# Second layers of three experts in plain float32, two of them weighted ahead, in a fused linear attention and mixture-of-experts kernel

### What is the reference?

```python
# x: (4, 1024, 128) float32; 16 heads of 8; 8 experts, top 2, hidden width 256
def attention(x, wq, wk, wv, wo, bo):
    q, k, v = [split_heads(x @ w.T) for w in (wq, wk, wv)]
    qf, kf = elu(q) + 1, elu(k) + 1
    denom = sum(qf * sum(kf, -2), -1) + 1e-6
    return merge_heads(qf @ (kf^T v) / denom) @ wo.T + bo

def moe(x, router_w, w1, b1, w2, b2):
    logits = einsum('th,eh->te', x, router_w)
    top, idx = top_k(logits, 2)
    combine = zeros(T, E).at[t, idx].add(softmax(top))
    hmid = gelu(einsum('th,efh->etf', x, w1) + b1)     # exact gelu
    y = einsum('etf,ehf->eth', hmid, w2) + b2
    return einsum('eth,te->th', y, combine)

x = x + attention(layernorm(x), ...)
x = x + moe(layernorm(x), ...)
```

### Which lines change?

The second layers of experts 0, 6 and 7 are done whole: one gelu instead of two, and one plain float32 matmul a chunk instead of three fp32r ones. Experts 6 and 7 (AHEAD_WEIGHED) are weighed ahead, and their products are summed in PSUM in two banks of half the tokens each; their output biases are joined to the weighed outputs of experts 3 and 2. Splitting of w2 covers experts 1 to 5 only, in parts of one, two and two experts. The lower parts of chunks (2, 1) and (3, 1) go from GpSimd to VectorE. The transpose of the combine weights comes after the first chunk of expert 3's hidden products. The fourth tile's second normalisation goes from ScalarE to VectorE, the second half's upper and lower parts come after the four maxima of the routing, and the routing's scratch is in SBUF instead of PSUM. The combine weights come by four loads, of experts 0, 1-2, 6-7 and 3-5.

```diff
@@ -41,12 +43,18 @@
     ROUTER, B1, B2 = 0, E, E + E * FC
     SMALLS = B2 + E
     AHEAD = 3
-    COMBINE_AT = 2
     W_PARTS = 4
     WARM = 6
 
-    LO_ON_POOL = [(2, 1), (3, 1), (4, 1), (5, 1)]
+    LO_ON_POOL = [(4, 1), (5, 1)]
     WX = P + E
+    AHEAD_WEIGHED = [6, 7]
+    WHOLE = [0] + AHEAD_WEIGHED
+    SPLIT = [e for e in range(E) if e not in WHOLE]
+
+    BIAS_JOINS = {6: 3, 7: 2}
+
+    W2_PARTS = [(1, 2), (2, 4), (4, 6)]
 
     with ExitStack() as ctx:
         def sb(name, shape, dt=F32):
@@ -121,15 +129,17 @@
         gap2 = sb("gap2", [P, OWN, E])
         gaps = sb("gaps", [P, OWN, E])
         tanh_gaps = sb("tanh_gaps", [P, OWN, E])
+        scratch = sb("scratch", [P, 6, OWN, E])
         combine = sb("combine", [P, E, OWN])
         combineT = sb("combineT", [E * OWN, P])
 
 
         hidden = sb("hidden", [P, len(LO_ON_POOL), HW])
-        hidden_hi = sb("hidden_hi", [P, E, FC, HW], F32R)
-        hidden_lo = sb("hidden_lo", [P, E, FC, HW], F32R)
+        hidden_whole = sb("hidden_whole", [P, len(WHOLE), FC, HW])
+        hidden_hi = sb("hidden_hi", [P, len(SPLIT), FC, HW], F32R)
+        hidden_lo = sb("hidden_lo", [P, len(SPLIT), FC, HW], F32R)
         combine_all = sb("combine_all", [P, E, HW])
-        weighted_y = sb("weighted_y", [P, E - 1, HW])
+        weighted_y = sb("weighted_y", [P, E - len(AHEAD_WEIGHED), HW])
         acc = sb("acc", [P, HW])
         combine_dram = nc.dram_tensor("combine_dram", [E * OWN, P], F32, kind="Internal").ap()
 
@@ -137,6 +147,7 @@
         center = center_router[:, 0:D]
         wo_sb = smalls_sb[:, SMALLS:SMALLS + D]
         woT_sb = w_attn_sb[:, 2 * D:3 * D]
+        top8, at_least, above, gap1, key8, chosen = [scratch[:, n, :, :] for n in range(6)]
         wqc, wvc = wqvc[:, 0:D], wqvc[:, D:2 * D]
 
 
@@ -150,16 +161,15 @@
         w_x1_ps, w_x1T_ps = bank[1][:, D:D + WX], bank[2][:, 0:D]
         x1_ps, x1T_ps = [bank[b][:, 0:WX] for b in (5, 0, 6, 3)], bank[4]
         xn2T_ps = [bank[7][:, 0:2 * P], bank[7][:, 2 * P:4 * P]]
-        scratch = bank[7][:, 0:6 * OWN * E].rearrange("p (n j e) -> p n j e", j=OWN, e=E)
-        top8, at_least, above, gap1, key8, chosen = [scratch[:, n] for n in range(6)]
         combT_ps = bank[7][0:E * OWN, 0:P]
         h_ps = [[bank[1], bank[2]], [bank[5], bank[0]], [bank[6], bank[3]]]
 
         h0_ps = [[bank[1 + h][:, 2 * c * P:2 * (c + 1) * P] for c in range(FC)] for h in range(2)]
         LAST = E - 1
-        OUTPUTS = [(e, slice(0, HW)) for e in range(E - 1)]
-        OUTPUTS += [(E - 1, slice(h * HW // 2, (h + 1) * HW // 2)) for h in range(2)]
-        y_ps = [bank[b] for b in (4, 7, 4, 7, 4, 7, 6, 3, 1)]
+        WEIGHED_AFTER = [e for e in range(E) if e not in AHEAD_WEIGHED]
+        y_ps = [bank[b] for b in (7, 4, 7, 4, 7, 4, 1)]
+
+        sum_ps = [bank[6], bank[3]]
 
         NAMES = """x_own_in x_other_in wk_in w_attn_in small_in w1_in w2_in
             unit_set one_set filled consts_set center_set ident_set masks_once masks_set
@@ -172,23 +182,32 @@
             xn2T_done xn2_hi_done xn2_lo_done logits_done
             route gaps_done tanh_done combine_done combT_ps_done combT_done comb_stored
             w1_lo_done w2_lo_done
-            h_done gelu_done hi_done hidden_weighed lo_dve lo_pool y_done weighed bias_base added  halves_first halves_second out_stored""".split()
+            h_done gelu_done hi_done hidden_weighed lo_dve lo_pool y_done weighed sum_done added  halves_first halves_second out_stored""".split()
         s = {n: sem(n) for n in NAMES}
         w1_hi_done = [sem(f"w1_hi_done{n}") for n in range(W_PARTS)]
-        w2_hi_done = [sem(f"w2_hi_done{n}") for n in range(W_PARTS)]
-        comb_in = [sem(f"comb_in{e}") for e in range(E)]
+        w2_hi_done = [sem(f"w2_hi_done{n}") for n in range(len(W2_PARTS))]
+
+        bias_base = {e: sem(f"bias_base{e}") for e in BIAS_JOINS.values()}
 
         pairs = [range(OWN // 2), range(OWN // 2, OWN)]
         halves = [range(OWN), range(OWN, TILES)]
         half_tiles = [slice(0, OWN), slice(OWN, TILES)]
         WP = WF // W_PARTS
         EXPERTS_PER_PART = E // W_PARTS
-        chunks = [(i, c) for i in range(E) for c in range(FC)]
-        LOADS = [0, 1, 2, LAST, 3, 4, 5, 6]
+        EXPERT = FC * P
+        split_chunks = [(i, c) for i in SPLIT for c in range(FC)]
+        LOADS = [(0, 1), (1, 3), (6, 8), (3, 6)]
+
+
+        load_in = [sem(f"comb_in{first}") for first, end in LOADS]
+        comb_in = [load_in[[a <= e < b for a, b in LOADS].index(True)] for e in range(E)]
 
         def part(n):
             return slice(n * WP, (n + 1) * WP)
 
+        def part2(n):
+            return slice(W2_PARTS[n][0] * EXPERT, W2_PARTS[n][1] * EXPERT)
+
         def cols(j, n=1):
             return slice(j * P, (j + n) * P)
 
@@ -196,7 +215,7 @@
             return slice((e * FC + c) * P, (e * FC + c + 1) * P)
 
         def nth(i, c, on_pool):
-            return sum(((k in LO_ON_POOL) == on_pool) for k in chunks if k <= (i, c))
+            return sum(((k in LO_ON_POOL) == on_pool) for k in split_chunks if k <= (i, c))
 
         def wait_lo(eng, i, c):
             on_pool = (i, c) in LO_ON_POOL
@@ -225,9 +244,9 @@
             sp.wait_ge(s["combT_done"], 1)
             sp.dma_start(combine_dram, combineT[:, :]).then_inc(s["comb_stored"], 16)
             sp.wait_ge(s["comb_stored"], 16)
-            for e in LOADS:
-                rows = combine_dram[e * OWN:(e + 1) * OWN, :].rearrange("(o j) p -> o (j p)", o=1)
-                sp.dma_start(combine_all[:, e, :], rows.broadcast_to([P, HW])).then_inc(comb_in[e], 16)
+            for n, (a, b) in enumerate(LOADS):
+                rows = combine_dram[a * OWN:b * OWN, :].rearrange("(o j) p -> o (j p)", o=1)
+                sp.dma_start(combine_all[:, a:b, :].rearrange("p e n -> p (e n)"), rows.broadcast_to([P, (b - a) * HW]))                    .then_inc(load_in[n], 16)
 
             for h, summed in enumerate(("halves_first", "halves_second")):
                 sp.wait_ge(s[summed], 1)
@@ -284,20 +303,19 @@
             pool.wait_ge(s["wk_in"], 16)
             g.tensor_scalar(x_boT[:, :], xT_sb[:, 0:HW], wk_sb[:, D:D + 1], None, ALU.add).then_inc(s["x_boT_done"], 1)
 
-            def lower_weights(whole, hi, lo, hi_done, lo_done, n):
-                pool.wait_ge(hi_done[n], 1)
-                g.tensor_tensor(lo[:, part(n)], whole[:, part(n)], hi[:, part(n)].bitcast(F32), ALU.subtract)\
-                    .then_inc(s[lo_done], 1)
+            def lower_weights(whole, hi, lo, hi_done, lo_done, t):
+                pool.wait_ge(hi_done, 1)
+                g.tensor_tensor(lo[:, t], whole[:, t], hi[:, t].bitcast(F32), ALU.subtract).then_inc(s[lo_done], 1)
 
             def split_w1(n, upper):
                 if upper:
                     upper_w1(pool, g.tensor_copy, n)
-                lower_weights(w1_sb, w1_hi, w1_lo, w1_hi_done, "w1_lo_done", n)
+                lower_weights(w1_sb, w1_hi, w1_lo, w1_hi_done[n], "w1_lo_done", part(n))
 
             def split_w2(n):
                 pool.wait_ge(s["w2_in"], 16)
-                g.tensor_copy(w2_hi[:, part(n)], w2_sb[:, part(n)]).then_inc(w2_hi_done[n], 1)
-                lower_weights(w2_sb, w2_hi, w2_lo, w2_hi_done, "w2_lo_done", n)
+                g.tensor_copy(w2_hi[:, part2(n)], w2_sb[:, part2(n)]).then_inc(w2_hi_done[n], 1)
+                lower_weights(w2_sb, w2_hi, w2_lo, w2_hi_done[n], "w2_lo_done", part2(n))
 
             split_w1(0, True)
             split_w1(1, True)
@@ -306,25 +324,22 @@
             split_w2(1)
             split_w1(3, True)
             split_w2(2)
-            split_w2(3)
 
             def lo(i, c):
                 pool.wait_ge(s["gelu_done"], i * FC + c + 1)
-                g.tensor_tensor(hidden_lo[:, i, c, :], hidden[:, LO_ON_POOL.index((i, c)), :], hidden_hi[:, i, c, :].bitcast(F32), ALU.subtract)\
-                    .then_inc(s["lo_pool"], 1)
+                g.tensor_tensor(hidden_lo[:, SPLIT.index(i), c, :], hidden[:, LO_ON_POOL.index((i, c)), :],
+                                hidden_hi[:, SPLIT.index(i), c, :].bitcast(F32), ALU.subtract).then_inc(s["lo_pool"], 1)
 
             def add(e):
                 pool.wait_ge(s["weighed"], e + 1)
                 pool.wait_ge(s["added"], e + 1)
                 g.tensor_tensor(acc[:, :], acc[:, :], weighted_y[:, e, :], ALU.add).then_inc(s["added"], 1)
 
-            lo(2, 1)
-            lo(3, 1)
             add(0)
             lo(4, 1)
             add(1)
             lo(5, 1)
-            for e in range(2, E - 2):
+            for e in range(2, 6):
                 add(e)
 
         @block.scalar
@@ -411,41 +426,39 @@
             act.wait_ge(s["xn2T_done"], 1)
             A.activation(xn2_hi[:, cols(0, 2)], xn2T_ps[0], ACT.Copy).then_inc(s["xn2_hi_done"], 1)
             scales2(1)
-            act.wait_ge(s["rstd2_done"], 2)
-            norm2(3)
             A.preload_act_table_set(GELU_TABLES)
 
-            def gelu(i, c):
```

(215 more changed lines are left out.)

### What does the profiler show before the change?

The page is one execution under the profiler, slowest core; times in us unless marked ns, Lnnn a source line. Parts: engine busy times, 40 slices in busy tenths (PEclk is TensorE's granted clock), DMA queues, the critical chain, the costliest instruction groups (busy, mean ns, idle before and its releaser), DMA issues.

```text
span 49.1 us, 796 instructions; the slowest of 8 cores (48.1 to 49.2 us)
## 1 busy us (share of the span) xinstructions
PE 42.0 (86%) x235; PEld 34.8 (71%) x235; DVE 32.0 (65%) x109; ACT 32.2 (65%) x71; POOL 34.6 (70%) x47
## 2 busy tenths in 40 slices
PE   1999989999999978999928999999999999968000
PEld 1899749999788943999814887887788778847000
DVE  2305984970056668769689750923799999996910
ACT  3600777563637885999999999999999944500000
POOL 1820069999999999999999509199999487487000
PEclk9999999999999999999999999999999999999999
DMA  0099898999500000000000025238996000000033
GB/s 0 22 278 284 131 192 227 293 360 380 247 7 13 0 0 0 0 0 7 0 0 13 8 87 158 102 122 295 292 375 243 25 13 0 0 0 0 7 112 102
DMA packets 2501, 5.40 MB, mean 110 GB/s; under 512 B 288, under 2 KB 960, under 8 KB 2240
## 3 DMA queue, kind: packets, MB, share of 16 engines
q1 hardware_dynamic: 2496, 5.34, 34.6%
HBM read 5.06 MB, written 0.28 MB: 109 GB/s over the span
## 4 chain that ended last, share of the span: by engine, by line
ACT 40%; PE 34%; DVE 9%; issue 4%; POOLq 3%; POOL 3%; DVEq 1%
ACT hidden_hi L421 15%; ACT bank L423 9%; PE bank L680 5%; ACT hidden L423 5%; PE bank L715 4%; PE bank L722 4%; ACT hidden_hi L430 3%; PE bank L694 3%; ACT bank L431 3%; POOLq L51 3%; POOL acc L319 3%; DVE bank L605 3%; PE bank L683 3%; ACT bank L445 2%; PE bank L758 2%
## 5 line engine op out<-in xcount | busy, mean ns | idle before, releaser
L289 POOL TENSOR_TENSOR w_lo<-w_sb,w_hi 128x512 fp32r<-128x512 f32 x8 | 10.2, 1278 | 0.6
L421 ACT ACTIVATE hidden_hi<-bank,smalls_sb 128x512 fp32r<-128x512 f32 x12 | 9.5, 794 | 0.0
L319 POOL TENSOR_TENSOR acc<-acc,weighted_y 128x512 f32<-128x512 f32 x6 | 7.8, 1294 | 1.9 <-DVE weighted_y L625 1.0
L809 PE MATMUL bank<-xn_hi,w_hi 128*128 128x256 f32 (+1 forms) x22 | 7.8, 355 | 1.3 <-DVE hidden_lo L610 1.2
L618 DVE TENSOR_TENSOR hidden_lo<-bank,hidden_hi 128x512 fp32r<-128x512 f32 x10 | 6.7, 678 | 2.9 <-ACT bank L423 2.9
L810 PE MATMUL bank<-xn_hi,w_lo 128*128 128x256 f32 (+1 forms) x22 | 7.3, 333 | 0.0
L813 PE MATMUL bank<-xn_lo,w_hi 128*128 128x256 f32 (+1 forms) x22 | 7.1, 332 | 0.0
L313 POOL TENSOR_TENSOR hidden_lo<-hidden,hidden_hi 128x512 fp32r<-128x512 f32 x4 | 5.2, 1288 | 2.8 <-ACT hidden L423 2.8
L839 PE MATMUL bank<-hidden_hi,w_hi 128*128 128x512 f32 (+1 forms) x18 | 6.6, 372 | 0.0
L840 PE MATMUL bank<-hidden_hi,w_lo 128*128 128x512 f32 (+1 forms) x18 | 6.6, 370 | 0.0
L809 PEld LDWEIGHTS bank<-xn_hi,w_hi 128*128 128x128 f32 x22 | 4.1, 188 | 2.9 <-DVE hidden_lo L610 1.9
(11 more groups left out here) (126 smaller groups left out, 91.5 us busy)
## 6 DMA issues: line engine op xcount, KB each, us to landing
combine_all<-combine_dram SPq DMA_DIRECT2D x8, 256.0 KB, 8.4
w_sb<-w1T SPq DMA_DIRECT2D x1, 1024.0 KB, 8.7
w_sb<-w2T SPq DMA_DIRECT2D x1, 1024.0 KB, 10.7
x_sb<-x_tok SPq DMA_DIRECT2D x2, 256.0 KB, 3.5
out<-acc SPq DMA_DIRECT2D x2, 128.0 KB, 1.8
w_attn_sb<-w_attn SPq DMA_DIRECT2D x1, 192.0 KB, 4.9
smalls_sb<-smalls SPq DMA_DIRECT2D x1, 80.0 KB, 5.2
wk_sb<-wkT SPq DMA_DIRECT2D x1, 64.5 KB, 3.8
```

What stands on the lines that cost most here:

```text
L289: g.tensor_tensor(lo[:, part(n)], whole[:, part(n)], hi[:, part(n)].bitcast(F32), ALU.subtract)\
L319: g.tensor_tensor(acc[:, :], acc[:, :], weighted_y[:, e, :], ALU.add).then_inc(s["added"], 1)
L421: A.activation(hidden_hi[:, i, c, :], h, ACT.Gelu, bias=bias).then_inc(s["hi_done"], 1)
L809: T.matmul(dst, w1_hi[:, chunk(i, c)], xn2_hi[:, t], start=True, stop=False)
```

### How long did it take before?

| | |
|---|---|
| Time, median of 3 (lowest to highest) | 51.51 us (51.01 to 51.57) |
| Profiled execution: its time, span of the slowest core | 50.95 us, 49.2 us |
| Spans of the eight cores | 48.1 to 49.2 us |
| Granted TensorE clock, cores | 0.987 to 1.000 |
| Busy: PE, DVE, ACT, POOL | 42.0 (86%), 32.0 (65%), 32.2 (65%), 34.6 us (70%) |
| Chain that ended last, by engine | ACT 40%, PE 34%, DVE 9% |

### Faster or slower?

The edit cost 3.9% of the run time.

| | before | after |
|---|---|---|
| Time, median (lowest to highest) | 51.53 us (51.01 to 51.57) | 53.55 us (53.02 to 53.89) |
| Ratio, after to before | | 1.039, 95% interval 1.026 to 1.053 |
| Spans of the cores | 48.1 to 49.2 us | 49.9 to 51.9 us |
| Busy: PE, DVE, ACT, POOL | 42.0, 32.0, 32.2, 34.6 us | 45.1, 32.4, 28.4, 29.5 us |

The forecast was 50.75 us (50.0 to 51.6), faster. The kernel became slower by 3.9%, although ScalarE lost 3.8 us of work and GpSimd 5.1 us.

What follows compares the result with a forecast made beforehand. TensorE was taken to bound the stage, VectorE's and GpSimd's finishing additions the very end. TensorE's terms, -1.2 + 1.05 + 0.25, gave about 0; earlier additions gave -0.7 to -0.8 us: 50.75 us, range 50.0 to 51.6.

Steps and rivals of the forecast that it cites:

- when the loads of the combine weights start: Loads of the combine weights: start about 0.9 us later, the last landing near 39.5 us.
- the moved transpose: On TensorE: the transpose of the combine weights goes behind one chunk, listed among what the change takes away.
- the moved lower part: Second half's lower part: made after the four maxima, about 0.25 us later, added to TensorE's time.
- The strongest way to the other side: Last load, three experts, lands past 40.5 us; output 5 waits for its bank, the weighing chain slides 1.5 us: 52.2 us.
- TensorE's sum: TensorE's changes: -1.2 + 1.05 + 0.25 = about 0 us, so it ends near 45.5 us.
- A plain float32 product of 512 columns: On TensorE: 0.88 us a call against 0.705 us split; six chunks cost 1.05 us more.
- The wait ahead of expert 3's hidden products: On TensorE: idle of 0.97 and 0.22 us, waiting for expert 0's lower hidden part, goes.
- seven iterations of twelve products: TensorE from 27.89 us: gapless six-matmul hidden products and six-matmul outputs, 0.235 us a matmul, to about 45.7 us.
- The gain behind TensorE: Finishing additions: chain one expert shorter, VectorE's last whole addition gone; finish at about 46.2 instead of 46.9 us.
- 1.3 us an addition: GpSimd's additions near the end: 1.3 us, ending at 45.4 us.

### Why was the prediction wrong?

**The main cause.** The forecast was 50.75 us, 1.5% faster; the kernel became 3.9% slower. The change moved the routing's scratch tiles from PSUM to SBUF, so that VectorE's small operations read both inputs from SBUF, and they were held up by GpSimd's conversions of the weights (casts and subtractions of 128x512 elements). Operations of 128x32 elements took 1.20, 0.63 and 1.29 us instead of 0.2 us, each ending within 0.05 us of a GpSimd instruction. With the scratch back in PSUM alone, the changed kernel fell from 53.55 to 52.32 us, from a ratio of 1.039 to 1.020 against the kernel before; with the scratch in SBUF as the only edit, the kernel before rose from 51.36 to 55.72 us, a ratio of 1.092. With one load an expert in both, the changed kernel took 53.20 us with the scratch in SBUF and 51.93 us with it in PSUM, ratios 1.037 (1.029 to 1.046) and 1.013 (1.006 to 1.020). So the scratch is about half to two thirds of the loss; the tail, below, is the likely rest. The Trainium skill, page "SBUF — State Buffer", section "Who interferes with whom", says that a VectorE instruction with two SBUF inputs contends with a GpSimd instruction that reads SBUF, and that the order of issue decides which of the two blocks; by that rule, the traces agree: the two operations that started between a GpSimd cast and its next subtraction took 0.18 us.

**The step that failed first: when the loads of the combine weights start.** The prediction put them 0.9 us later, counting the moved transpose and the moved lower part, and never priced the move of the scratch, though the diff shows it. They were issued 2.0 us later; with the scratch back in PSUM 1.0 us later, about as forecast, so the unpriced scratch is the whole miss of this step. From there on every step of the sum slid: VectorE waited 1.15 and 1.48 us for the loads, and TensorE 1.39 and 0.35 us for the banks that VectorE frees, after 1.17 us for the combine weights themselves.

**How much of the scratch's delay counts depends on the order behind it.** In the kernel before, TensorE transposes the combine weights ahead of expert 3, so a delay of 3.4 us stopped it for 3.1 us on one core, where its clock fell to 0.50 as well and the next twelve products took 4.9 us instead of 2.8 us. The time rose by 4.4 us in all. In the changed kernel the transpose stands behind a chunk of 0.7 us, and part of the 2.2 us was hidden: 1.2 us of the time came back when the scratch returned to PSUM.

**The strongest way to the other side was the right kind, with another origin.** The prediction named a late load of three experts, then output 5 waiting for its bank, and 52.2 us. The late loads and the bank waits came, but in the core read here at outputs 2 and 3, and because all loads started late. The merging itself weighed little: with one load an expert the changed kernel took 53.20 us, ratio 1.037 against 1.039. Together with the scratch in PSUM it took 51.93 us, against 52.32 us with the scratch alone, a difference within the intervals.

**TensorE's sum was right, apart from the waits.** A plain float32 product of 512 columns was estimated at 0.88 us. The two calls start at 27.25 us and the second product behind them at 29.19 us; less 0.235 us for the first of these, that is 1.7 us, 0.85 us each. The eight calls of 256 columns took 3.62 us, 0.45 us each against 0.44 us. The wait ahead of expert 3's hidden products, 0.97 and 0.22 us, did go. One reading was not: seven iterations of twelve products from 27.89 us on would take 19.7 us, while TensorE ended 17.8 us later, as the same sentence says; nothing in the sum rests on the seven. With the scratch in PSUM, one load an expert, the transpose first and expert 3 weighed first, TensorE ended 0.2 us earlier than in the kernel before, counted from the same point: about 0, as forecast.

**The gain behind TensorE was wrong too.** The prediction expected the additions to end earlier by 0.7 us, since their chain is one expert shorter. In that same kernel, where TensorE hardly waits, the finishing additions still ended 0.54 us later than before. What went is VectorE's one addition ahead of the finish, 0.8 us; GpSimd makes six additions before and after. On one core, counted from the same point, GpSimd's last four start 0.76 us later than before (18.52 against 17.76 us), since VectorE joins the first of two output biases only after it has weighed expert 3's output and both chunks of expert 6's hidden. They take 5.96 us instead of 5.60 us, and end 1.1 us after TensorE. So they end 1.1 us later than before, which is more than the 0.8 us that went. The sum had 1.3 us an addition, where the kernel before already had 1.43 us from one to the next. So even without the scratch's cost no gain was found: the ratio there was 1.014, with an interval of 0.997 to 1.032, which leaves open whether it is slower than before or equal. How the remaining loss splits between the late bias join, the merged loads and the place of the transpose is not settled by whole times. In the profiled executions the finish came 0.4 us earlier with one load an expert (the scratch in PSUM), 0.3 us earlier with the transpose first as well, and 0.05 us earlier with expert 3 weighed first. No run put the bias join back by itself, so its share is worked out from the traces and not shown by an edit.

### What carries over to other kernels?

When a diff moves a small scratch tile between PSUM and SBUF, look at what GpSimd runs at that time: with both inputs in SBUF a 0.2 us operation of VectorE can last as long as GpSimd's, and a chain of dependent ones meets several. Price a late producer by those who wait for it: only where a consumer has less slack than the delay does the delay count. When TensorE is relieved, the additions that end the kernel have to be priced as a chain of their own, from the last operand that each waits for.

### What did the runs show of the hardware?

In the kernel before with the routing's scratch in SBUF as the only edit, TensorE's granted clock fell to half on all eight cores around the long wait for the combine weights, on some while it lasted and on others behind it. Core 0 waited 3.11 us, to 28.08 us; its clock was 1.00 to 27 us and 0.53 over 27 to 29 us, so it fell before the wait was over. Core 4 waited 2.3 us, to 29.15 us, and was busy 0.88 of the 2 us from 29 us, with the clock at 1.00 until 31 us, then at 0.54 and 0.61 until 35 us. In the changed kernel core 0 kept 1.00 to the end, through waits of 1.17 and 1.39 us. Two neighbouring cores of it, 2 and 3, fell at about 31 us, in the middle of steady work. Core 2's windows:

```profile
29.00:31.00 2.00, 2.00 (x10) 1.63 (x9) 1.07 (x3) 2.00 (x5) 0.00 (x0) 1.00 0.13 33
31.00:33.00 2.00, 2.00 (x9) 1.65 (x9) 1.29 (x2) 2.00 (x4) 0.00 (x0) 0.84 0.97 99
33.00:35.00 2.00, 0.56 (x3) 0.09 (x1) 0.67 (x2) 2.00 (x5) 0.00 (x0) 0.81 0.67 222
```

There the clock was 0.81 to the end, after full load from 29 to 31 us, and the last products took 4.37 us instead of 3.62 us. That level lies between the engine's two; what set it is not shown.
